# Score banks, maximum banks and the order of TensorE's work in the attention steps of a two-layer cross-attention kernel

## The diff under test

The scores go to three PSUM banks of one bank each, a half step (two heads) to a bank, with one exponential over 512 columns for each half. The maxima go round three banks. The step's order on TensorE is now: first maximum, score pair of the other half of the rows, outputs, second maximum, other score pair, jobs. The accumulated outputs are copied one step sooner (`P_O`), and three jobs are placed up to two steps otherwise (`A_XN`, `A_Q`, `A_SPLIT`).

```diff
-A_LOAD, A_CT, A_K, A_STATS, A_RSTD, A_XN, A_XT, A_Q, A_V = -51, -38, -35, -36, -35, -34, -32, -30, -26
+A_LOAD, A_CT, A_K, A_STATS, A_RSTD, A_XN, A_XT, A_Q, A_V = -51, -38, -35, -36, -35, -35, -32, -29, -26
-A_SPLIT, A_MT = A_MAX + 9, A_MAX + 12
+A_SPLIT, A_MT = A_MAX + 7, A_MAX + 12
-P_O, P_OT, P_ON, P_PROJ = 18, 25, 31, 33
+P_O, P_OT, P_ON, P_PROJ = 17, 25, 31, 33
...
-        score = [ps[:, 0:2, :].rearrange("p b (i n) -> p (b i) n", i=2),
-                 ps[:, 2:4, :].rearrange("p b (i n) -> p (b i) n", i=2)]
-        maxs = [ps[:, 4, :], ps[:, 5, :]]
+        score = [ps[:, b, :].rearrange("p (i n) -> p i n", i=2) for b in range(3)]
+        maxs = [ps[:, b, :] for b in range(3, 6)]
...
-            def scores(g):
+            def score_pair(g, f):
...
-                if g >= 2:
-                    pe.wait_ge(z["exp_done"], g - 1)
+                q = 2 * g + 1 - f
+                if q >= 3:
+                    pe.wait_ge(z["exp_done"], q - 2)
                 for i in range(2):
-                    for f in range(2):
-                        rows = stack[HALF * f:HALF * f + HALF, slot, s // KT * 2 + i]
-                        nc.tensor.matmul(score[g % 2][:, 2 * f + i, :], rows[:, kt * P:(kt + 1) * P], rows[:, NK:KQ],
-                                         start=True, stop=True).then_inc(z["qk_done"], 1)
+                    rows = stack[HALF * f:HALF * f + HALF, slot, s // KT * 2 + i]
+                    nc.tensor.matmul(score[q % 3][:, i, :], rows[:, kt * P:(kt + 1) * P], rows[:, NK:KQ],
+                                     start=True, stop=True).then_inc(z["qk_done"], 1)
...
-                if m:
-                    pe.wait_ge(z["mx_taken"], 2 * m + f - 1)
+                if 2 * m + f >= 3:
+                    pe.wait_ge(z["mx_taken"], 2 * m + f - 2)
...
-                pe.wait_ge(z["exp_done"], p + 1)
+                pe.wait_ge(z["exp_done"], 2 * p + 2)
...
+                if m is not None:
+                    maximum(m, 0)
                 if layer.step(g, 0) is not None:
-                    scores(g)
-                for f in range(2):
-                    if m is not None:
-                        maximum(m, f)
+                    score_pair(g, 1)
+                if p is not None:
+                    outputs(p)
+                if m is not None:
+                    maximum(m, 1)
+                if layer.step(g, 0) is not None:
+                    score_pair(g, 0)
                 for name, u in layer.jobs(g):
                     job(name, u)
-                if p is not None:
-                    outputs(p)
...
-                    act.wait_ge(z["qk_done"], 4 * (g + 1))
                     if g >= 4:
 
                         act.wait_ge(z["pv_done"], g - 3)
-                    nc.scalar.activation(probs[:, g % 4], score[g % 2], ACT.Exp, scale=SCALE).then_inc(z["exp_done"], 1)
+                    for f in (1, 0):
+                        act.wait_ge(z["qk_done"], 4 * g + 4 - 2 * f)
+                        nc.scalar.activation(probs[:, g % 4, 2 * f:2 * f + 2], score[(2 * g + 1 - f) % 3], ACT.Exp, scale=SCALE
+                                             ).then_inc(z["exp_done"], 1)
```

More of the change, by code:

```diff
@@ L694, in maximum @@
                     pe.wait_ge(z["stack_in"][slot], 16 * STACK_DMAS * (u // SLOTS_U + 1))
-                if m:
-                    pe.wait_ge(z["mx_taken"], 2 * m + f - 1)
+                if 2 * m + f >= 3:
+                    pe.wait_ge(z["mx_taken"], 2 * m + f - 2)
                 rows = stack[HALF * f:HALF * f + MROW, slot, s // QT]
-                nc.tensor.matmul(maxs[f], rows[:, NK + t * P:NK + (t + 1) * P], rows[:, 0:NK],
+                nc.tensor.matmul(maxs[(2 * m + f) % 3], rows[:, NK + t * P:NK + (t + 1) * P], rows[:, 0:NK],
                                  start=True, stop=True).then_inc(z["mx_ready"], 1)
@@ L720, in transpose_experts @@
                     pe.wait_ge(w_exp_in, 16 * W_EXP_DMAS[0])
-                    pe.wait_ge(z["exp_done"], layer.steps)
+                    pe.wait_ge(z["exp_done"], 2 * layer.steps)
                 if k >= 4:
@@ L913, in maximum @@
                     dve.wait_ge(z["mp_step"], MAX_PARTS * (c - 1))
-                nc.vector.tensor_reduce(row_max[:, c % 2, t, 4 * f + h:4 * f + h + 1], maxs[f], axis=AX.X,
+                nc.vector.tensor_reduce(row_max[:, c % 2, t, 4 * f + h:4 * f + h + 1], maxs[(2 * m + f) % 3], axis=AX.X,
                                         op=ALU.max, negate=True).then_inc(z["mx_taken"], 1)
```

## The program it belongs to

```python
# layer 0: q1,k1 and q2,k2 from two weight sets, one set of values
attn1 = softmax(einsum('bhqd,bhkd->bhqk', q1, k1) * SCALE)
attn2 = softmax(einsum('bhqd,bhkd->bhqk', q2, k2) * SCALE)
x = einsum('bhqk,bhkd->bhqd', attn1 - lambda_full * attn2, v1)
x = rmsnorm(x) * norm_w ; x = x @ proj_w.T + proj_b
# layer 1: out = einsum('bhqk,bhkd->bhqd', softmax(Q K^T / sqrt(8)), V) @ W_o + b_o
# after each: x = x + attention(layernorm(x), ctx);  x = x + experts(layernorm(x) or x)
```

## Baseline

| | |
|---|---|
| median of three runs | 1119.2 us (1118.7 to 1119.67) |
| the profiled execution's own time | 1119.23 us |
| its span | 1117.5 us |
| busy share of TensorE / VectorE / ScalarE / GpSimd | 86% / 68% / 55% / 37% |
| mean granted TensorE clock | 0.939 |
| largest line of the chain that ended last | VectorE's maximum, L914, 18% |

### One profiled run, no edit

The page is one execution under the profiler, slowest core; times in us unless marked ns, Lnnn a source line. Parts: engine busy times, 40 slices in busy tenths (PEclk is TensorE's granted clock), DMA queues, the critical chain, the costliest instruction groups (busy, mean ns, idle before and its releaser), DMA issues.

```text
span 1117.5 us, 22719 instructions
## 1 busy us (share of the span) xinstructions
PE 958.7 (86%) x7545; PEld 440.2 (39%) x7545; DVE 763.6 (68%) x2058; ACT 615.4 (55%) x897; POOL 414.5 (37%) x674
## 2 busy tenths in 40 slices
PE   4799999999999999883999956899999995599992
PEld 2133333333333333261666632233333332366661
DVE  4878788878787888626444448778898975544444
ACT  2167776767777777771333331477777672233331
POOL 5245443444444442332222333224455435122221
PEclk9999999999999999986999985599999996799996
DMA  4155452323232212102111124122444200111114
GB/s 124 48 158 144 112 139 68 95 53 95 55 91 58 87 49 69 50 15 70 38 41 41 40 86 113 41 60 68 100 112 104 82 12 27 32 39 43 40 37 125
DMA packets 82468, 79.98 MB, mean 72 GB/s; under 512 B 10604, under 2 KB 74324, under 8 KB 82356
## 3 DMA queue, kind: packets, MB, share of 16 engines
q1 hardware_dynamic: 70948, 45.38, 15.6%
q0 software_dynamic: 11408, 33.15, 9.8%
HBM read 28.09 MB, written 21.60 MB: 44 GB/s over the span
## 4 chain that ended last, share of the span: by engine, by line
PE 56%; DVE 26%; issue 7%; DMA 4%; ACT 3%; POOL 2%; SPq 1%; ACTq 0%; DVEq 0%; POOLq 0%
DVE row_max L914 18%; PE ps L1381 13%; PE ps L698 10%; PE ps L712 10%; PE ps L686 6%; PE ps L1403 4%; PE ps L1392 3%; PE ps L625 2%; DVE x_all L544 2%; ACT s_act L1345 2%; PE ps L634 1%; DVE xn L977 1%; PE ps L631 1%; DMA stack<-max_rows 1%; POOL rows_in L1171 1%
## 5 line engine op out<-in xcount | busy, mean ns | idle before, releaser
L914 DVE TENSOR_REDUCE row_max<-ps 128x1 f32<-128x512 f32 x768 | 495.1, 683 | 111.0 <-PE ps L698 107.5
L808 ACT ACTIVATE probs<-ps 128x1024 f32<-128x1024 f32 x384 | 390.9, 1025 | 127.7 <-PE ps L686 122.8
L698 PE MATMUL ps<-stack 62*128 62x512 bf16 x768 | 239.4, 404 | 47.8 <-DVE row_max L914 41.5
L712 PE MATMUL ps<-probs,vpad 128*32 128x256 f32 x3072 | 249.5, 393 | 1.1 <-ACT outT L802 0.9
L1381 PE MATMUL ps<-w_exp,s_rowsT 128*128 x312 | 155.0, 620 | 6.2 <-ACT s_act L1345 3.0
L686 PE MATMUL ps<-stack 64*128 64x256 bf16 x1536 | 153.6, 278 | 3.8 <-DMA stack<-max_rows 3.8
L1316 POOL DMA_INDIRECT results<-s_out,s_place x78 | 74.9, 960 | 214.7 <-DVE s_dest L1539 198.5
L1339 ACT COPY s_hidT<-ps 128x512 f32<-128x512 f32 x78 | 45.7, 586 | 160.6 <-PE ps L1392 160.6
L698 PEld LDWEIGHTS ps<-stack 62*128 62x128 bf16 x768 | 62.9, 94 | 161.7 <-DVE row_max L914 128.1
L1527 DVE COPY s_out<-ps 128x128 f32<-128x128 f32 x78 | 22.8, 292 | 139.0 <-PE ps L1403 136.9
L686 PEld LDWEIGHTS ps<-stack 64*128 64x128 bf16 x1536 | 44.5, 94 | 163.2 <-issue 101.8
(11 more groups left out here) (199 smaller groups left out, 978.2 us busy)
## 6 DMA issues: line engine op xcount, KB each, us to landing
stack<-parts SPq DMA_DIRECT2D x96, 128.0 KB, 3.4
rows_in<-zero_rows POOLq DMA_DIRECT2D x21, 520.0 KB, 4.5
w_exp<-in_L_ffn_w_dram POOLq DMA_DIRECT2D x40, 256.0 KB, 3.6
stack<-parts SPq DMA_DIRECT2D x48, 192.0 KB, 3.6
stack<-parts SPq DMA_DIRECT2D x96, 64.0 KB, 2.6
s_rows<-rows_in SPq DMA_DIRECT2D x78, 65.0 KB, 1.8
ctx_sb<-in_ctx_dram SPq DMA_DIRECT2D x16, 256.0 KB, 2.9
w_exp<-results SPq DMA_DIRECT2D x32, 128.0 KB, 2.5
```

The lines of the kernel that those rows point to most:

```text
L698: nc.tensor.matmul(maxs[f], rows[:, NK + t * P:NK + (t + 1) * P], rows[:, 0:NK], start=True, stop=True).then_inc(z["mx_ready"], 1)
L712: ins = nc.tensor.matmul(oacc[32 * i:32 * i + 32, col, :], vpad[:, col, pp, kt, i, :], probs[:, p % 4, i, :], start=(s == 0), stop=(s % 8 ...
L808: nc.scalar.activation(probs[:, g % 4], score[g % 2], ACT.Exp, scale=SCALE).then_inc(z["exp_done"], 1)
L914: nc.vector.tensor_reduce(row_max[:, c % 2, t, 4 * f + h:4 * f + h + 1], maxs[f], axis=AX.X, op=ALU.max, negate=True).then_inc(z["mx_taken ...
```

## Expected

VectorE and TensorE hold each other up in attention, no engine full. Recovering 35 us of VectorE's 107.5 us wait, expert stages unchanged, gives 1119.2 - 35 = 1084 us, range 1055 to 1116 us.

## Timing with the edit

Change in run time: -6.7%.

| | before | after |
|---|---|---|
| median | 1118.95 us (1115.69 to 1119.67, 4 runs) | 1042.64 us (1040.61 to 1046.01, 4 runs) |
| ratio, with its 95% interval | 1 | 0.9326 [0.9293, 0.936] |
| span of the profiled execution | 1117.5 us | 1044.2 us |
| mean granted TensorE clock | 0.939 | 0.937 |
| first and last exponential start | 53.3 and 927.0 us | 49.7 and 853.1 us |

The kernel is 76 us faster. What lies behind the last exponential did not change (1117.5 - 927.0 = 190.5 us before, 1044.2 - 853.1 = 191.1 us after), so the time came out ahead of it, from the stretch that holds both attentions. Between its first and last exponential, the attention of layer 0 is 44.6 us shorter (431.3 to 386.7 us) and that of layer 1 21.5 us (216.5 to 195.0 us).

What follows compares the result with a forecast made beforehand.

Steps and rivals of the forecast that it cites:

- What bounds the stage: Attention stage: no engine full; a 1.71 us step is VectorE's 1.44 us busy plus 0.26 us waiting for the maximum's matmul.
- the 7.3 us that the prediction has TensorE wait for VectorE: Attention from 200 to 330 us: TensorE waits 7.3 us for VectorE to hand a bank back.
- the share of it that comes back: Whole execution: about a third of VectorE's 107.5 us wait for the maximum's matmul is recovered, 35 us.
- three engines almost equally loaded: Attention step after the change: floor near 1.44 us, not expected to be reached; 1.62 us a step forecast.
- the cost of ScalarE: Attention exponentials: 384 more instructions cost ScalarE 180 ns more a step, its busy time going from 1.26 to about 1.44 us.
- The way to the other side: Attention: ScalarE falls behind, stalling score pairs 0.04 us more than VectorE gains in each of 384 steps; 1135 us; slower 0.19.
- spreading the maxima: Attention step on TensorE: spread maxima and a third bank let VectorE hold up to three maxima of work during a job.
- the risk: Attention on ScalarE: the outputs' copy now waits for the same step's matmuls, part of the slower case of 1135 us.

## Afterwards

### Why the prediction was wrong in size and right in direction

The main cause of the measured 76 us is that TensorE may now work up to three maxima ahead of VectorE, where it was two. With the old order and places, the half exponentials and three score banks alone gave 1121.5 us, no gain; the third maximum bank beside them gave 1066.6 us, 54.9 us less, and VectorE's idle time ahead of its maximum fell from 111.5 to 59.7 us. The new order of a step together with the new places of the jobs and of the outputs' copy brought the other 24 us. The two overlap: with the new order and places but two maximum banks the kernel took 1080.2 us, so each is worth about 17 us less when the other is there. Counted first or last, the bank is worth 54.9 or 37.6 us, the order with the places 41.3 or 24.0 us; by the mean of the two the bank has the larger part, 46 against 33 us.

- **What bounds the stage** was read rightly: the prediction said that a step is VectorE's work plus its wait for the maximum's matmul, 1.44 + 0.26 us. After the change the work is 1.47 us and the wait 0.06 us. VectorE's whole idle time ahead of its maximum fell from 111.0 to 37.3 us, by 73.7 us, beside 73.3 us of span. The wait was the right pool to draw from. That the two numbers meet is in part luck: with the four places put back alone, that idle time was 57.7 us below the kernel before and the span only 44.6 us. (Of the 7.3 us that the prediction has TensorE wait for VectorE, the row gives VectorE 6.9 us.)
- **The step that failed is the share of it that comes back.** The prediction took "about a third" of 107.5 us, 35 us; 107.5 - 31.8 = 75.7 us came back, seven tenths. So the time came out at 1042.6 us, 41 us below the forecast 1084 and 12 us below the range. The share was not worked out from the trace, it was a hedge. The one ground that the prediction gives near it, three engines almost equally loaded, hangs on the cost of ScalarE (below).
- **TensorE's time was left out.** The prediction counted what VectorE waits and took TensorE's work as given. But two maxima that had to wait for a bank ran one after the other, 0.81 us, and two that found their banks free ran together, 0.39 us. With the third bank put in alone the maxima's matmuls filled 197.5 us of TensorE in place of 239.7 us; from the kernel before to the kernel after TensorE is busy 34.0 us less. How much of the difference between a third and seven tenths is this and how much is ScalarE, no run separates.
- **ScalarE's cost was too high.** Two activations of 603 ns for one of 1026 ns were taken as 180 ns of busy time more a step, which put ScalarE level with VectorE at 1.44 us. One by one they cost that (2 x 601 ns against 1026), but two in a row overlap: with the old order and all new banks, two half exponentials in a row took 1.09 us, 0.11 us less than twice 0.60. In the kernel after, ScalarE's busy time in exponentials rose from 390.9 to 431.7 us, 40.8/384 = 0.11 us a step, and ScalarE stands at 1.33 us. The Trainium skill (ScalarE: Activation LUTs, "What ACT_TABLE_LOAD costs") has this overlap, about 93 ns for activations back to back, and for one with immediate scale and bias 186 ns plus 0.833 ns for each column, from which an estimate is 613 and 1039 ns for 512 and 1024 columns; the trace agrees to about 2% with 601 and 1026 ns, and roughly on the overlap (0.11 us).
- **The way to the other side**, ScalarE falling behind with three half buffers of scores, did not come about. The half exponentials and three score banks alone gave a ratio of 1.0017 [0.9997, 1.0038]; with the new order they even brought 7.6 us (1087.8 to 1080.2 us).
- **The parts were not told apart.** The prediction gave the gain to spreading the maxima and to the third bank together. With all the new banks and the old places the new order took 1072.1 us, the old one 1066.6: with three maximum banks the order pays only with the places, which are worth 29.5 us there. Of these, the outputs' copy a step sooner, of which the prediction saw only the risk, is worth about 7.6 us; the other 22 us go with the places of three jobs, which it left out. Which of the three is still open, as is the old order with the new job places; neither was tried.

A rule of the Trainium skill points the same way (Perfetto Trace Analysis, "Optimization Strategy"): a gap that repeats on the engine that should be full can mean too few buffers. Here the trace agrees: with two maximum banks VectorE's idle time ahead of its maximum was 19.9 us in 130 us of attention, with a third bank and nothing else changed 9.9 us, and in the kernel after 4.8 us.

### What to carry to other kernels

Where two engines each show waits for the other in the same stage, and neither is full (here TensorE at 93% and VectorE at 84% of the stretch), add up the idle time of the engine that takes from the shared buffers, ahead of the shared operation. Here one more buffer alone gave about half of it back (111.5 to 59.7 us), and with the order and the places 74 of 111 us, until VectorE's own work filled 1.47 of the 1.53 us of a step. Look also at what the other engine does while it waits: here it ran by itself a matmul that could have run beside another. When an instruction moves within a step, look at what must be ready sooner for it, a copy or a transpose on another engine, and move that too: here, with three maximum banks, the order paid nothing until its neighbours had moved (1072.1 against 1066.6 us). A wait row is not time: when the outputs' copy alone was put back, TensorE's weight loads waited 17.6 us for it, and the kernel took 7.6 us more.

### What the runs showed of the hardware

A maximum's matmul of 512 columns in one half of TensorE's rows and two score matmuls of 256 columns in the other ran in 0.39 us together, as long as the first took alone; so did two maxima's matmuls, one in each half (0.38 us). Splitting an exponential of 1024 columns cost ScalarE 0.11 us of busy time a step and not the 0.18 us by single durations, as two halves in a row overlap (1.09 us for the two); with the old order on TensorE, where the scores of both halves come together, it cost 0.06 us (390.9 to 414.4 us over 384 steps).
